# Cross attention scores as two 64-row products side by side, with keys expanded to four head blocks in place of eight

### Which function is being tuned?

```python
def _L0_xattn_ref(Q, K, V, mask, Wq, bq, Wk, bk, Wv, bv, Wo, bo):
    q = _split_heads(Q @ Wq.T + bq)
    k = _split_heads(K @ Wk.T + bk)
    v = _split_heads(V @ Wv.T + bv)
    scale = 1.0 / jnp.sqrt(jnp.asarray(D / H, q.dtype))
    scores = jnp.einsum('bhqd,bhkd->bhqk', q, k) * scale
    scores = jnp.where(mask == 0, jnp.asarray(-1000000000.0, scores.dtype), scores)
    probs = jax.nn.softmax(scores, axis=-1)
    z = jnp.einsum('bhqk,bhkd->bhqd', probs, v)
    z = z.transpose(0, 2, 1, 3).reshape(Q.shape[0], Q.shape[1], D)
    return z @ Wo.T + bo

x = x + _L0_xattn_ref(_layernorm(x, axis=-1), ctx_1024, ctx_1024, mask_1x1xSxS2_ik0, ...)   # x: (32, 256, 256), ctx: (32, 77, 256)
```

### What does the change do?

Copy c of the keys now keeps the rows of two heads, head c in the upper 64 rows and head c + 4 in the lower 64, so four copies hold what eight held. The scores of two units are computed as two products over 64 rows each, one on partitions 0 to 63 and one on partitions 64 to 127, into two banks, issued one after the other. Units are therefore issued in pairs, at every second place of the loop; VectorE's mask of unit n gets a wait for the transposes of unit n - 6, which read the buffer it writes. The selection matrix of 0 and 1 is folded from eight columns to four once, at the start.

```diff
-        KT1 = carve(o_cols, 0, [P, KD, NB, HK, C])
+        KT1 = carve(o_cols, 0, [P, KD, NB, 4, C])
...
                     t, r = CROSS[n]
-                    b = take(("s1", n), (e1_ready, n))
-                    m, lo = 4 * r // HK, 4 * r % HK
-                    mm(b[:, 0:4 * C], QT[:, m, t * P:(t + 1) * P], KT1[:, m, t // 2, lo:lo + 4, :].rearrange("p a n -> p (a n)"),
-                       start=True, stop=True).then_inc(full_of(("s1", n)), 1)
+                    m = r // 2
+                    for i in range(2):
+                        take(("s1", n + i), (e1_ready, n + i))
+                    for i in range(2):
+                        rows = slice(64 * i, 64 * i + 64)
+                        mm(bank_of(("s1", n + i))[:, 0:4 * C], QT[rows, m, t * P:(t + 1) * P],
+                           KT1[rows, m, t // 2, :, :].rearrange("p a n -> p (a n)"), start=True, stop=True).then_inc(full_of(("s1", n + i)), 1)
...
-                    if u + LAG1 < len(CROSS) and (s == 0 or u + LAG1 >= EARLY):
+                    if (u + LAG1) % 2 == 0 and u + LAG1 < len(CROSS) and (s == 0 or u + LAG1 >= EARLY):
                         cross_scores(u + LAG1)
...
-                    for n in range(EARLY // 2):
-                        in_next(cross_scores, n)
+                    in_next(cross_scores, 0)
                 to_features(8, xn, 1)
                 mixed_keys(0, 1)
                 if s < UNROLL - 1:
-                    for n in range(EARLY // 2, EARLY):
-                        in_next(cross_scores, n)
+                    in_next(cross_scores, 2)
...
+            tt(W["head_rows"][:, 0:4], W["head_rows"][:, 0:4], W["head_rows"][:, 4:HK], ALU.add).then_inc(rows_set, 1)
             ts(negm[:], W["mask_i"][:], 0.0, NEG, ALU.is_equal, ALU.mult).then_inc(negm_set, 1)
+            dve.wait_ge(rows_set, 1)
...
-                            last = stt(KT1[:, m, bb], wide(b[:, m * 256 + bb * C:m * 256 + (bb + 1) * C], [P, HK, C], 1), W["L0_xattn_bk"][:, m:m + 1],
-                                       wide(W["head_rows"][:], [P, HK, C], 2), ALU.add, ALU.mult)
+                            last = stt(KT1[:, m, bb], wide(b[:, m * 256 + bb * C:m * 256 + (bb + 1) * C], [P, 4, C], 1), W["L0_xattn_bk"][:, m:m + 1],
+                                       wide(W["head_rows"][:, 0:4], [P, 4, C], 2), ALU.add, ALU.mult)
...
                 def cross_softmax(n):
 
                     dve.wait_ge(full_of(("s1", n)), full_at(("s1", n), it))
+                    if n >= E1R:
+                        dve.wait_ge(full_of(("t1", n - E1R)), full_at(("t1", n - E1R), it))
```

More of the change, by code:

```diff
@@ L361, in bass_cross_local_conv_mix_kernel @@
         bq_set, negm_set, rot_set, conv_set, omr_set = (sem(n + "_set") for n in ("bq", "negm", "rot", "conv", "omr"))
-        rows_zero = sem("rows_zero")
+        rows_zero, rows_set = sem("rows_zero"), sem("rows_set")
         pq_ready, third_ready = signal("pq_ready", len(CONV)), signal("third_ready", len(CONV))
```

### What did one profiled run look like?

The page is one execution under the profiler, slowest core; times in us unless marked ns, Lnnn a source line. Parts: engine busy times, 40 slices in busy tenths (PEclk is TensorE's granted clock), DMA queues, the critical chain, the costliest instruction groups (busy, mean ns, idle before and its releaser), DMA issues.

```text
span 844.0 us, 15243 instructions; the slowest of 8 cores (828.2 to 844.0 us)
## 1 busy us (share of the span) xinstructions
PE 760.9 (90%) x5388; PEld 639.4 (76%) x5418; DVE 546.4 (65%) x1682; ACT 450.6 (53%) x1019; POOL 425.2 (50%) x492
## 2 busy tenths in 40 slices
PE   4789899977899989999999898999989989999986
PEld 3457688766789977887887676798868978888765
DVE  2597956659625763666667979665786556556654
ACT  0264584434634542666665554955377435666572
POOL 2684852518421625756540739616674228566520
PEclk7899899999758986999999999999999999999999
DMA  8910202032002025334410002000300102234300
GB/s 142 278 54 1 76 1 76 1 129 73 6 0 64 8 31 177 84 66 73 72 40 0 26 1 76 1 2 1 131 2 10 43 1 64 65 77 78 65 14 26
DMA packets 54243, 45.07 MB, mean 53 GB/s; under 512 B 5128, under 2 KB 51096, under 8 KB 54168
## 3 DMA queue, kind: packets, MB, share of 16 engines
q1 hardware_dynamic: 54168, 44.10, 21.1%
HBM read 42.77 MB, written 1.31 MB: 52 GB/s over the span
## 4 chain that ended last, share of the span: by engine, by line
PE 29%; DVE 11%; issue 5%; ACT 5%; POOL 2%; POOLq 0%; DVEq 0%; ACTq 0%
PE bank L1073 10%; PE bank L1086 3%; ACT e_cols L1211 2%; PE bank L987 2%; PE bank L544 1%; DVE h_cols L1811 1%; PE bank L1050 1%; PE bank L917 1%; PE bank L575 1%; DVE o_cols L1816 1%; PE bank L1006 1%; DVE ss L1798 1%; PE bank L823 1%; DVE mx L1689 1%; PE bank L847 1%
## 5 line engine op out<-in xcount | busy, mean ns | idle before, releaser
L1073 PE MATMUL bank<-qk_cols,o_cols 128*128 128x129 f32 x1024 | 131.0, 281 | 0.9 <-DVE mx L2009 0.9
L1073 PEld LDWEIGHTS bank<-qk_cols,o_cols 128*128 128x128 f32 x1024 | 120.1, 192 | 8.5 <-issue 1.9
L2198 POOL TENSOR_TENSOR o_cols<-h_cols 128x256 f32<-128x256 f32 x128 | 75.7, 612 | 96.5 <-PE bank L1077 36.0
L1211 ACT ACTIVATE e_cols<-e_cols,mx 128x256 f32<-128x256 f32 (+1 forms) x256 | 108.2, 483 | 12.1 <-DVE mx L1788 12.0
L1217 ACT COPY e_cols<-bank 128x512 f32<-128x512 f32 (+1 forms) x144 | 83.6, 581 | 56.4 <-PE bank L901 28.4
L2001 DVE TENSOR_TENSOR e_cols<-bank,third 128x512 f32<-128x512 f32 x64 | 44.2, 690 | 56.3 <-ACT third L1405 56.3
L2158 POOL TENSOR_TENSOR h_cols<-h_cols,rotl 128x256 f32<-128x256 f32 x64 | 62.0, 987 | 33.2 <-DVE h_cols L1811 30.9
L2199 POOL TENSOR_TENSOR o_cols<-h_cols 128x512 f32<-128x512 f32 x64 | 73.3, 1145 | 0.0
L2178 POOL TENSOR_TENSOR h_parts<-h_cols,o_parts 128x256 fp32r<-128x256 f32 x48 | 35.9, 757 | 68.5 <-ACT o_parts L1331 68.2
L2110 POOL TENSOR_TENSOR low_w<-raw_w,high_w 128x1408 fp32r<-128x1408 f32 (+1 forms) x16 | 40.0, 2503 | 55.5 <-ACT high_w L1186 55.5
L1962 DVE TENSOR_TENSOR h_cols<-bank,keepT 128x512 f32<-128x512 f32 x64 | 43.8, 689 | 27.2 <-PE bank L1006 24.6
(11 more groups left out here) (289 smaller groups left out, 2023.3 us busy)
## 6 DMA issues: line engine op xcount, KB each, us to landing
qk_cols<-tap_rows SPq DMA_DIRECT2D x64, 260.0 KB, 3.5
raw_qkv<-in_L_ffn_wqkv SPq DMA_DIRECT2D x4, 1536.0 KB, 8.4
raw_w<-in_w1p SPq DMA_DIRECT2D x4, 1408.0 KB, 11.9
raw_w<-in_w2p SPq DMA_DIRECT2D x4, 768.0 KB, 12.6
raw_wo<-in_L_ffn_wo SPq DMA_DIRECT2D x4, 512.0 KB, 8.8
xin<-in_x SPq DMA_DIRECT2D x2, 512.0 KB, 6.1
out<-y SPq DMA_DIRECT2D x2, 512.0 KB
w_L_xattn_Wk<-in_L_xattn_Wk SPq DMA_DIRECT2D x2, 256.0 KB, 4.9
```

The lines of the kernel that those rows point to most:

```text
L1073: last = mm(b[:, lo:lo + P + 1], S4[:, (u + 1) % DR, n, jt, :], band[:, (u + 1) % BR, n, jt:jt + P + 1][:, ::-1], start=j == 0 and jt == 0 ...
L1211: last = f(e, e, ACT.Exp, bias=mx[:, u % ER, g:g + 1], scale=sign)
L2198: g.tensor_tensor(S4[:, u % DR, n], after, middle, op)
```

### What were the times without the change?

| | |
|---|---|
| median of 3 runs | 846.35 us (846.11 to 882.53) |
| profiled execution, slowest core | 845.96 us, its span 844.0 us |
| spans of the 8 cores | 828.2 to 844.0 us |
| TensorE busy | 760.9 us, 90% |
| VectorE busy | 546.4 us, 65% |
| ScalarE busy | 450.6 us, 53% |
| GpSimd busy | 425.2 us, 50% |
| costliest group, TensorE L1073 (convolution), 128x129, 1024 of them | 131.0 us busy |

### What happened to the run time?

The kernel now needs 0.95% more time.

Over 20 executions of each kernel the median went from 844.86 us (833.88 to 882.53) to 849.58 us (842.17 to 859.58). The ratio of the two is 1.0095, with a 95% interval of 1.0058 to 1.0132: the changed kernel is slower by about 1%, 0.6 us past the upper end of the predicted range. The ratio leaves disturbed executions out, so it isn't the quotient of the two medians; on the chips of the experiments more were disturbed, which is why some intervals there are wide.

The account below looks back on a forecast made before the run. It took VectorE to set the pace in the cross attention and the key expansion to lie on the path at the start. 1.6 + 0.6, less a little, made 2 us: 844.3 us, range 840.0 to 849.0.

Parts of the forecast that it names:

- the new order of TensorE's work: Cross attention: the prediction gave it no term; it only said the new wait for unit n - 6 should have passed.
- VectorE sets the pace in the cross attention: Cross attention: VectorE busy 9.55 and 9.52 of 10 us, its four operations per unit unchanged, so TensorE doesn't set the pace.
- The new wait for unit n - 6 will have passed.: VectorE's masks in the cross attention: the wait should have passed by the time VectorE gets there.
- The strongest way to the other side is the clock: Cross attention: with a fifth less work TensorE may be held at half clock and outlast VectorE; some 852 us.
- A pair costs about what one product did.: Cross attention scores: 64-row halves overlap, so a pair should cost about what one product of 0.33 us did.
- The sum of TensorE's saving: Score products: 16 pairs save about 5 us of TensorE in all, nearly all where VectorE sets the pace.
- a pair in the mixing feed-forward: Two early pairs inside the mixing feed-forward may give 0.3 us each, 0.6 us in the sum.
- The smaller keys take 1.6 us off the start.: Key expansion at the start: four products go from 0.85 to about 0.45 us each, 1.6 us off.
- Nothing else moves.: Rest of the kernel: the sum has no other term; the second step's expansion runs under TensorE's convolution and gives little.

### Why was the prediction wrong?

The prediction was 844.3 us in a range of 840.0 to 849.0, two microseconds faster; the kernel came out 0.95% slower, with a median of 849.58 us. A change within 2% was forecast, its direction was not.

The step that failed is that the new order of TensorE's work was put at nothing. The main cause of the loss is the order in which the pairs put the work on TensorE. With the smaller keys and full 128-row products, the single products at their old places took the time of before (ratio 0.9996), and the same products issued in pairs were slower by 1.2% (ratio 1.0122, 1.0033 to 1.0211) on the same chip. Neither the smaller keys nor 64-row products are needed for the loss. Between those two kernels the first cross attention went from 43.4 to 45.3 us, the second from 47.1 to 48.7 and what follows it from 341.5 to 344.3, in the mean of the cores; for the change itself the three grew by 2.3, 0.9 and 3.0 us. What the order does is told below for the cross attentions; how it lengthens the part behind them stays open.

- *VectorE sets the pace in the cross attention, so nothing on TensorE costs time there.* Half right. From the first mask to the last the stage went only from 25.6 to 26.1 us. But from the last mask to the first rotation of the local attention it went from 17.6 to 19.4 us, and there VectorE waits for TensorE's output product, 1.9 us in place of 0.4 on one core. In the second cross attention it failed in the middle too: on five of the eight cores VectorE's mask of the ninth unit waited 1.0 to 1.2 us for its scores. A busy share of 9.5 of 10 us in one stretch of a stage says nothing of the others.
- *The new wait for unit n - 6 will have passed.* VectorE showed no wait for it. The prediction looked at the wait that the diff writes and not at the ones that the order makes. Scores and transposes take six banks in turn. In the old order, a score and a transpose by turns, the transposes of unit n got the bank of the transposes of unit n - 3, long copied out. In the order of two and two they get the bank of the scores of unit n + 3, which VectorE has yet to read, and TensorE's waits turned from GpSimd's multiplication to VectorE's maximum. With four banks for the scores and two for the transposes, and the instructions in the same order, the end of the first cross attention fell from 19.4 to 18.0 us with 64-row pairs and from 19.6 to 17.7 us with full-row pairs. The banks do this together with the clock. With the banks of the change, the three cores that had no half clock in that end, with each pair issued twice, took 17.6 us, as before, those with 1.5 to 2.0 us of it 18.8 to 19.0, and those with 4.0 to 5.0 us of it 20.1 to 20.4; with the banks apart, cores with 1.5 or 1.6 us of it took 18.0. It takes both, the new waits and half clock, to make the whole loss there.
- *The strongest way to the other side is the clock: TensorE has a fifth less to do, looks idle and is held at half clock, and the kernel takes some 852 us.* The half clock came: 0.9 us before, 14.9 us after in the first cross attention. The reason given for it is not enough. It fits one run: with each pair issued twice, TensorE had more to do and the half clock fell to 4.3 us. But with single 64-row products TensorE was busy 10.00 of 10 us at a granted clock of 0.50, and the two cross attentions took 53.8 and 63.2 us; over 128 rows, in the same order, they took 43.4 and 47.1 us with 3.0 and 2.1 us at half clock. So there it is the rows and not the busy time that keep the clock down; what first lowers it isn't shown. The order matters as well: full-row products had 3.0 us of half clock one by one and 6.8 us in pairs. The Trainium skill, page "TensorE: Matmul & The Clock Gate", section "Part 1: The HAM clock gate", says that the gate follows how busy TensorE has been recently; read as the busy time of a profile, that doesn't agree with the 10.00 of 10 us at 0.50 here. For the change itself the 64 rows are the smaller part: with the banks apart, 64-row pairs took 44.0 us in the first cross attention and full-row pairs 43.5 us, so some 0.5 us.
- *A pair costs about what one product did.* Right: 0.79 us a pair where a unit took 0.69 to 0.79 us. The same page of the Trainium skill, section "Part 3: Packing small matmuls", says that products on distinct rows of the array run concurrently, and the trace agrees. The sum of TensorE's saving was mis-sized by counting: 32 records are 16 units, so 5 us is the saving of one cross attention and not of both, and a pair in the mixing feed-forward would save 0.7 us and not 0.3. What those two early pairs gave wasn't measured by itself: the stage that ends with their first mask went from 369.9 to 368.3 and 370.6 us in two profiles. Inside the cross attentions no gain showed.
- *The smaller keys take 1.6 us off the start.* Mis-sized: a product took 0.53 us and not 0.45, so it is 1.3 us. The start was 4.7 and 3.6 us shorter in two profiles, with 8.1 and 10.2 us of half clock in it in place of 14.9. Where the other 2 to 3 us come from wasn't settled, and there is one profile of before; with the pairs alone, on the old keys, the start was 1.6 us shorter too.
- *Nothing else moves.* This left out the second step. Its cross attention went from 47.1 to 48.0 us, mostly by that wait for the ninth unit's scores, and what follows it from 340.2 to 343.2 us, with 29.9 us of half clock in place of 19.9. By core, the remainder was 345 us or more on five cores, all of which had taken 48.2 us or more in the second cross attention; in the profile before no core was above 344 us. The banks don't explain it: with them apart, full-row pairs still took 48.3 us and 64-row pairs 48.2. In the kernel with full-row pairs and the banks apart, 3.4 us of half clock in the second cross attention cost 1.4 us or more, where before the change they cost 0.2 at most. Why the pairs make the second cross attention so open to the clock, and why more half clock follows, stays open.

### What carries over to other kernels?

When work is reordered on an engine that takes buffers in turn, write out which buffer each item gets before and after, and whose release it then waits for: the turn pairs other items with each other even where no wait is written anew. Read the end of a stage apart from its middle, since there another engine may be on the path, and half clock costs time only where TensorE has no slack left. And give matmuls over part of the rows a partner that runs beside them, or look at the granted clock first: alone they may cost more than the zeros that they leave out.

### What did the runs show of the hardware?

- Single 64-row products in float32, among full transposes and value products, were granted half clock for 33.3 us of a stage of 53.8 us and TensorE was busy 10.00 of 10 us in two windows on end at 0.50. The same kernel over 128 rows had 3.0 us of it, and with two 64-row products at a time there were 14.9 us.
- Two 64-row products on the two halves of the rows, 308 columns each in float32, took 0.79 us together.
- Without any change of the kernel, a stage differs by core with the half clock that it gets: from the first rotation of the second layer of local attention to the first matmul of the convolution the eight cores of before took 120.0 to 139.0 us, with 6.8 to 56.4 us at half clock, and the two slowest cores of the kernel are the two with the most.
- A key product of 128x308 on VectorE took 0.53 us and one of 128x616 took 0.85 us, so half the width was 62% of the time.
- Beside 1.00 and 0.50 the cores' records hold a third granted clock, 0.81, for up to 120 us on end, with two cores of a die at a time or all four.
